# Result tables strictly in turn, and a GpSimd lead of gathers that shrinks from seven to three

## The chip, the cores and the metric

The kernel runs on one core of a Trainium2 chip. The metric is the device time of one execution in microseconds (us). Three runs of the kernel before are given below.

## What is computed

The input is 32 sequences of 64 tokens with 256 features. A layer norm and a cross attention that mixes features (a softmax over a 256 by 256 matrix for each sequence) come first, with a residual. Then comes a mixture of 64 experts, of which each token takes 8, with room for 128 tokens in an expert:

```python
out = jnp.einsum('bde,bse->bsd', attn, v)
...
xe = jnp.zeros((E, CAP, d), x.dtype).at[se, pos].set(xf[tok], mode='drop')
h = jax.nn.silu(jnp.einsum('ecd,edi->eci', xe, gate_proj)) * jnp.einsum('ecd,edi->eci', xe, up_proj)
ye = jnp.einsum('eci,eid->ecd', h, down_proj)
contrib = jnp.where(valid[:, None], ye[se, posc], 0.0) * flat_w[order][:, None]
out = jnp.zeros((m, d), x.dtype).at[tok].add(contrib)
...
x = x + _L0_xattn_ref(_layernorm(x, axis=-1), ctx_2048, ctx_2048)
x = x + _L0_ffn_ref(_layernorm(x, axis=-1), L0_ffn_router_weight, L0_ffn_gate_proj, L0_ffn_up_proj, L0_ffn_down_proj)
```

All of it is float32.

## The kernel before

The first 103 us do the attention and the router. They write three tables to HBM: `table` (one row of 320 numbers per token: the normalised features and the router's shares), and two result tables `sum0` and `sum1`. `sum0` starts as the attention's output, `sum1` as zeros. They also make `index`, which holds the tokens of each expert.

Then come the 64 experts, one pass of 128 token slots each. In this text G(e) is the gather of expert e: one indirect DMA on GpSimd's queue that brings 128 rows of `table` to `xe` (line 367). S(e) is its scatter: one indirect DMA with an add, on the same queue, that adds the expert's output `ye` to 128 rows of a result table (line 379). Between them lie, for each expert, TensorE transposes of `xe` (line 741), a copy on ScalarE (604), the gate and up products on TensorE (755), Silu on ScalarE (609), the product `h` on VectorE (527), a transpose of `h` (748), a copy of it on VectorE (521), the down product on TensorE (733) and a copy of it to `ye` on ScalarE (599).

These engines run in steps. In step s TensorE does, in this order: the down product of expert s-3, the transposes of `xe` of expert s (which wait for G(s)), the transpose of `h` of expert s-2, and the gate and up products of expert s-1. So the down product of expert e stands behind the transposes of expert e+2 in TensorE's queue, and so behind the landing of G(e+2). ScalarE copies `ye` of expert e once S(e-4) has landed, since `ye` has four buffers (line 598).

GpSimd's order is written out by hand. First come seven gathers (LEAD = 7), then, for each e, G(e+7) and S(e), until the gathers end. S(e) waits for `ye` of e, and for the scatter before it into the same table, since two that add to one row must not overlap (lines 373 to 378). Even experts go to `sum0`, odd ones to `sum1`, but the last, S(63), goes to `sum0` as well.

SyncE's queue does the plain DMAs. Once the scatters into a table have landed it loads that table to SBUF, in eight pieces of 256 KB (line 282). The adds of the two tables on VectorE (536) follow piece by piece, each as soon as both pieces are there, and then the eight stores of the output (286). `sum1`, whose last scatter is S(61), is loaded first; `sum0` after S(63).

Of the kernel before, what the change touches and what calls it, by code (L numbers as in the profile page):

```python
# [13 lines left out]
EXPERTS, INNER, TOPK = 64, 96, 8  # L14
# [2 lines left out]
RING = 4  # L17
XRING = 8
LEAD = 7
SUMS = 2  # L20
GROUP = 2
EARLY = GROUP * TILES
# [23 lines left out]
def build(nc, tok, wgu, wd, wr, out):  # L46


    table = nc.dram_tensor("table", [TOKENS + P, ROW], F32, kind="Internal").ap()
    sums = [nc.dram_tensor(f"sum{n}", [TOKENS + P, D], F32, kind="Internal").ap() for n in range(SUMS)]  # L50
    out_rows = out.rearrange("b s d -> (b s) d")

    with ExitStack() as ctx:
# [3 lines left out]
        def sem(name):  # L57
            return ctx.enter_context(nc.semaphore(name))
# [69 lines left out]
        span = TOKENS // P * D  # L128
        last = [flat_w[:, n * span:(n + 1) * span] for n in range(SUMS)]

# [62 lines left out]
        gathered = [sem(f"gathered{r}") for r in range(XRING)]  # L193
        scattered = [sem(f"scattered{n}") for n in range(SUMS)]
        xeT_ready, xeT_copied, gu_ready, sg_ready, h_ready = map(sem, (
# [31 lines left out]
        @block.sync  # L227
        def _(sp):
            def load(t):
                sp.dma_start(tok_sb[:, t, :], tok[t * P:(t + 1) * P, :]).then_inc(tok_loaded[t], 16)  # L230

            def keep(t):

                sp.wait_ge(x1_ready, t + 1)
                sp.dma_start(sums[0][t * P:(t + 1) * P, :], x1[:, t, :]).then_inc(x1_stored, 16)

            def publish(t):

                sp.wait_ge(shares_ready, t + 1)
                sp.wait_ge(row_ready, t + 1)  # L240
                sp.dma_start(table[t * P:(t + 1) * P, :], row[:, t % RING, :]).then_inc(row_stored[t % RING], 16)

            def weights(e, count, loaded):
                w = e % SLOTS
                sp.dma_start(wgu_sb[:, w:w + count, :], wgu[:, e:e + count, :]).then_inc(loaded, 16)
                sp.dma_start(wd_sb[:, w:w + count, :], wd[:, e:e + count, :]).then_inc(loaded, 16)

            for t in range(4):
                load(t)
            sp.dma_start(wr_sb[:, :, :], wr).then_inc(wr_loaded, 16)  # L250
            for t in range(4, FETCH):
                load(t)
            sp.wait_ge(zeros_set, 1)

            sp.dma_start(table[TOKENS:TOKENS + P, :], zeros[:, :]).then_inc(zeros_stored, 16)
            sp.dma_start(sums[0][TOKENS:TOKENS + P, :], zeros[:, 0:D]).then_inc(zeros_stored, 16)
            sp.dma_start(sums[1].rearrange("(a p) d -> p a d", p=P),
                         zeros[:, 0:D].unsqueeze(1).broadcast_to([P, TOKENS // P + 1, D])
                         ).then_inc(zeros_stored, 16)

            for t in range(TILES):
                if t + FETCH < TILES:
                    load(t + FETCH)
                weights(t * GROUP, GROUP, weights_loaded)
                keep(t)
                if t >= 1:
                    publish(t - 1)
            publish(TILES - 1)

            for j in range(LATES):  # L270

                sp.wait_ge(ye_copied, LATE_STEP * j + LATE)
                weights(EARLY + j * LATE, LATE, late_loaded[j])

            sp_last = [s.rearrange("(p a) d -> p (a d)", p=P) for s in (a[0:TOKENS, :] for a in sums)]
            out_view = out_rows.rearrange("(p a) d -> p (a d)", p=P)
            w = span // LAST
            for n in reversed(range(SUMS)):

                sp.wait_ge(scattered[n], 16 * SCATTERS[n])  # L280
                for c in range(LAST):
                    sp.dma_start(last[n][:, c * w:(c + 1) * w], sp_last[n][:, c * w:(c + 1) * w]
                                 ).then_inc(last_loaded[c], 16)
            for c in range(LAST):
                sp.wait_ge(last_added, c + 1)
                sp.dma_start(out_view[:, c * w:(c + 1) * w], last[0][:, c * w:(c + 1) * w]).then_inc(out_stored, 16)
            sp.wait_ge(out_stored, 16 * LAST)

        @block.gpsimd
        def _(pool):  # L290
# [72 lines left out]
            def gather(e):  # L363
                r = e % XRING
                if e >= XRING:
                    pool.wait_ge(h_ready, e - XRING + 1)
                pool.indirect_dma_start(xe[:, r, :], None, table,  # L367
                                        bass.IndirectOffsetOnAxis(ap=index[:, e:e + 1], axis=0)
                                        ).then_inc(gathered[r], 16)

            def scatter(e):


                n = e % SUMS if e < EXPERTS - 1 else 0
                pool.wait_ge(ye_copied, e + 1)
                if e >= SUMS:

                    pool.wait_ge(scattered[n], 16 * (e // SUMS if e < EXPERTS - 1 else SCATTERS[0] - 1))
                pool.indirect_dma_start(sums[n], bass.IndirectOffsetOnAxis(ap=index[:, e:e + 1], axis=0),  # L379
                                        ye[:, e % RING, :], None, compute_op=ALU.add  # L380
                                        ).then_inc(scattered[n], 16)
# [5 lines left out]
            pool.wait_ge(x1_stored, 16 * TILES)  # L387
            for e in range(LEAD):
                gather(e)
            for e in range(EXPERTS):  # L390
                if e + LEAD < EXPERTS:
                    gather(e + LEAD)
                scatter(e)
            for n in range(SUMS):
                pool.wait_ge(scattered[n], 16 * SCATTERS[n])

# [365 lines left out]

CONSTS = 8
ZEROS = 3
SCATTERS = (EXPERTS // SUMS + 1, EXPERTS // SUMS - 1)
KEY_BITS = KEY.bit_length() - 1
SCALE = float(D) ** -0.5

# [23 lines left out]
```

## Time and profile before

| | |
|---|---|
| median of 3 runs | 336.41 us (335.49 to 336.87) |
| profiled execution, its own time | 334.66 us |
| its span from the first to the last instruction | 332.9 us |
| first gather, first scatter, last scatter start | 103.7, 114.5, 312.5 us |
| busy in the span: TensorE, weight loads | 214.0, 152.0 us |
| VectorE, ScalarE, GpSimd | 130.3, 133.0, 222.3 us |

The profiled execution is 1.75 us below the median; 1.8 us of its time lie outside its span. In the timeline each row is one instruction or a few alike: its start, its length, engine, line, operation, output and inputs, and in brackets how long the engine was idle before it and what ended that. In the chain of waits each row is a piece of the path that ended last; a piece named DMA is the time from a transfer's issue to its landing. The granted clock is a share: 1.0 is 2.4 GHz, 0.5 is 1.2 GHz.

### The profile page before, as it was taken

The numbers are of one execution on the slowest core, as the hardware profiler recorded it, in microseconds if no ns is written. First come the engines' busy times: TensorE is split into PE (matmuls) and PEld (weight loads), VectorE is DVE, ScalarE is ACT, GpSimd is POOL, SyncE is SP. The second block draws the span as 40 slices with busy tenths as digits, with TensorE's granted clock in tenths as the row PEclk, the third lists the DMA queues.
The fourth block names the chain that finished last, engine by engine and source line by source line (L and its number), as shares of the span: only waits on it lengthen the run. The fifth ranks groups of instructions, "written<-read, shape, count | busy, mean of one in ns | idle before, by whom it ended". The sixth has DMA issues, their size and how long they took to land.

```text
span 332.9 us, 4686 instructions
## 1 busy us (share of the span) xinstructions
PE 214.0 (64%) x1177; PEld 152.0 (46%) x1177; DVE 130.3 (39%) x465; ACT 133.0 (40%) x434; POOL 222.3 (67%) x274
## 2 busy tenths in 40 slices
PE   7688999999763996864657566666566657451000
PEld 3355555555541784743546444645454445340000
DVE  2779999999981132121112112121111212120023
ACT  2578989888761452232222222322322222220000
POOL 7457565666444788878878888787887888876200
PEclk9999999999975599599677979597987998997555
DMA  7997768464542489667777866767777465555968
GB/s 244 388 375 261 237 232 250 134 193 136 187 128 66 114 188 207 135 132 162 170 159 165 164 158 130 136 160 158 165 176 155 93 99 88 100 68 63 277 200 311
DMA packets 33498, 57.95 MB, mean 174 GB/s; under 512 B 4288, under 2 KB 19136, under 8 KB 33472
## 3 DMA queue, kind: packets, MB, share of 16 engines
q1 hardware_dynamic: 21184, 38.77, 37.0%
q0 software_dynamic: 12288, 18.88, 31.3%
q8 instruction: 10, 0.16, 0.2%
q14 instruction: 16, 0.13, 0.1%
HBM read 39.91 MB, written 17.73 MB: 173 GB/s over the span
## 4 chain that ended last, share of the span: by engine, by line
DMA 27%; issue 22%; POOL 20%; DVE 18%; ACT 6%; PE 4%; SPq 1%; DVEq 0%; ACTq 0%; POOLq 0%
DMA sum<-ye,index 24%; POOL xe L367 10%; POOL sum L379 9%; DVE sbias L415 3%; ACT probs L549 2%; DVE chosen L477 2%; DMA wgu_sb<-sum 2%; DVE expert_hot L483 2%; ACT xeT L604 1%; DVE h L527 1%; DVE stats L424 1%; DVE tok_sb L429 1%; DVE slot_hot L470 1%; DMA tok_sb<-in_tok 1%; DVE p_marked L455 1%
## 5 line engine op out<-in xcount | busy, mean ns | idle before, releaser
L379 POOL DMA_INDIRECT sum<-ye,index x64 | 100.8, 1575 | 27.3 <-issue 17.7
L367 POOL DMA_INDIRECT xe<-table,index x64 | 63.1, 986 | 24.2 <-issue 13.7
L741 PE MATMUL ps<-ident,xe 128*128 128x128 f32 x128 | 31.7, 336 | 68.3 <-DMA xe<-table,index 68.0
L599 ACT ACTIVATE ye<-ps 128x256 f32<-128x256 f32 x64 | 24.6, 384 | 125.6 <-DMA sum<-ye,index 121.9
L527 DVE SCALAR_TENSOR_TENSOR h<-ps,xe,sg 128x96 f32<-128x96 f32 x64 | 20.4, 318 | 114.8 <-ACT sg L609 114.8
L755 PE MATMUL ps<-wgu_sb,xeT 128*128 128x192 f32 x256 | 64.6, 384 | 0.0
L741 PEld LDWEIGHTS ps<-ident,xe 128*128 128x128 f32 x128 | 17.3, 165 | 90.5 <-DMA xe<-table,index 81.8
L755 PEld LDWEIGHTS ps<-wgu_sb,xeT 128*128 128x128 f32 x256 | 49.9, 229 | 0.2
L733 PE MATMUL ps<-wd_sb,hT 96*128 96x256 f32 x128 | 45.0, 437 | 0.4 <-DVE hT L521 0.4
L521 DVE COPY hT<-ps 96x128 f32<-96x128 f32 x64 | 18.3, 286 | 43.5 <-PE ps L748 43.5
L549 ACT ACTIVATE probs<-ps,sbias 128x256 f32<-128x256 f32 x64 | 29.5, 473 | 4.6 <-DVE sbias L415 4.2
L604 ACT ACTIVATE xeT<-ps 128x256 f32<-128x256 f32 x64 | 24.2, 378 | 7.2 <-PE ps L741 7.0
L733 PEld LDWEIGHTS ps<-wd_sb,hT 96*128 96x128 f32 x128 | 25.5, 224 | 1.2 <-DVE hT L521 0.6
L294 POOL TENSOR_SCALAR ve<-mv 128x1 f32<-128x1 f32 x32 | 8.1, 254 | 22.7 <-DVE mv L432 20.2
L748 PE MATMUL ps<-ident,h 128*96 128x128 f32 x64 | 20.6, 322 | 3.1 <-DVE h L527 2.8
L609 ACT ACTIVATE sg<-ps 128x96 f32<-128x96 f32 x64 | 16.3, 255 | 13.8 <-PE ps L755 13.6
L692 PE MATMUL ps<-ones 128*128 128x384 f16 x84 | 20.5, 348 | 0.0
L344 POOL TENSOR_TENSOR vT<-tok_sb,srec 128x256 f32<-128x256 f32 x16 | 14.8, 922 | 8.6 <-DVE srec L465 8.6
L415 DVE TENSOR_REDUCE sbias<-ps 128x4 f32<-128x1024 f32 x16 | 19.5, 1218 | 2.5 <-PE ps L623 2.4
L677 PE MATMUL ps<-expert_tok,slot_hot 128*128 128x64 f16 x128 | 18.0, 298 | 3.0 <-ACT expert_tok L580 3.0
L296 POOL TENSOR_TENSOR rstd<-ve,neg_half 128x1 f32<-128x1 f32 x32 | 17.7, 552 | 2.7
L636 PE MATMUL ps<-probs,vT 128*64 128x256 f32 x128 | 17.3, 392 | 2.3 <-POOL vT L344 1.4
(77 smaller groups left out, 289.0 us busy)
## 6 DMA issues: line engine op xcount, KB each, us to landing
wgu_sb<-in_wgu SPq DMA_DIRECT2D x32, 384.0 KB, 3.6
tok_sb<-in_tok SPq DMA_DIRECT2D x16, 384.0 KB, 5.4
wd_sb<-in_wd SPq DMA_DIRECT2D x32, 192.0 KB, 4.6
wgu_sb<-sum SPq DMA_DIRECT2D x16, 256.0 KB, 5.4
table<-row SPq DMA_DIRECT2D x16, 160.0 KB, 1.8
sum<-zeros SPq DMA_DIRECT2D x1, 2176.0 KB, 12.0
sum<-tok_sb SPq DMA_DIRECT2D x16, 128.0 KB, 3.9
out_x<-wgu_sb SPq DMA_DIRECT2D x8, 256.0 KB, 4.4
```

Source lines behind the costliest of these rows:

```text
L367: pool.indirect_dma_start(xe[:, r, :], None, table, bass.IndirectOffsetOnAxis(ap=index[:, e:e + 1], axis=0)).then_inc(gathered[r], 16)
L379: pool.indirect_dma_start(sums[n], bass.IndirectOffsetOnAxis(ap=index[:, e:e + 1], axis=0), ye[:, e % RING, :], None, compute_op=ALU.add). ...
L415: dve.reduce_max(sbias[:, a1, :], scores_ps(a1).rearrange("p b (c d) -> p (b c) d", c=DC), axis=AX.X, negate=True).then_inc(sbias_ready, 1)
L527: dve.scalar_tensor_tensor(h[:, a, :], gu_ps(a)[:, INNER:2 * INNER], xe[:, r, D + e:D + e + 1], sg[:, a, :], ALU.mult, ALU.mult).then_inc( ...
L549: act.activation(probs[:, a, n * D:(n + 1) * D], scores_ps(a)[:, n // DC, (n % DC) * D:(n % DC + 1) * D], ACT.Exp, bias=sbias[:, a, n:n + ...
L599: act.activation(ye[:, r, :], ye_ps(a), ACT.Copy).then_inc(ye_copied, 1)
L604: act.activation(xeT[:, a, :], xeT_ps(a), ACT.Copy).then_inc(xeT_copied, 1)
L692: pe.matmul(spin_ps, ones[:, :], ones[:, :].unsqueeze(1).broadcast_to([P, SPIN_COLS // P, P]), start=False, stop=False)
L733: pe.matmul(ye_ps(a), hT[:, a, :], wd_sb[:, e % SLOTS, :], start=True, stop=True).then_inc(ye_ready, 1)
L741: mm = pe.transpose(xeT_ps(a)[:, c * P:(c + 1) * P], xe[:, r, c * P:(c + 1) * P], ident[:, :])
L748: pe.transpose(hT_ps(a), h[:, a, :], ident[:, :]).then_inc(hT_ready, 1)
L755: mm = pe.matmul(gu_ps(a), xeT[:, a, c * P:(c + 1) * P], wgu_sb[:, e % SLOTS, c * 2 * INNER:(c + 1) * 2 * INNER], start=(c == 0), stop=(c ...
```

## The change

Two things change. The last scatter keeps its turn, so S(63) goes to `sum1`, 32 scatters go to each table, and `sum0`, whose last scatter is now S(62), is loaded first. And GpSimd no longer issues a gather before every scatter: before S(11), S(23), S(35) and S(47) the gather is left out, so that each later gather comes one scatter later than it did. The lead of gathers over scatters is 7 up to e = 10, then 6, 5, 4, and 3 from S(48) on.

```diff
+LEAST = 3
+CLOSER = 12
...
-            for n in reversed(range(SUMS)):
+            for n in range(SUMS):
                 sp.wait_ge(scattered[n], 16 * SCATTERS[n])
...
-                n = e % SUMS if e < EXPERTS - 1 else 0
+                n = e % SUMS
                 pool.wait_ge(ye_copied, e + 1)
                 if e >= SUMS:
-                    pool.wait_ge(scattered[n], 16 * (e // SUMS if e < EXPERTS - 1 else SCATTERS[0] - 1))
+                    pool.wait_ge(scattered[n], 16 * (e // SUMS))
...
+            ahead = LEAD
             for e in range(EXPERTS):
-                if e + LEAD < EXPERTS:
-                    gather(e + LEAD)
+                if ahead < EXPERTS and not (e % CLOSER == CLOSER - 1 and ahead - e > LEAST):
+                    gather(ahead)
+                    ahead += 1
                 scatter(e)
...
-SCATTERS = (EXPERTS // SUMS + 1, EXPERTS // SUMS - 1)
+SCATTERS = (EXPERTS // SUMS, EXPERTS // SUMS)
```

GpSimd's queue at its end, before: the first row is G(63), the second S(56), and the last two are S(62) and S(63) (xe is the gathered input, sum0 and sum1 the result tables).

```order
L367 DMA xe<-table,index 128x320
L379 DMA sum0<-ye,index 2176x256
L379 DMA sum1<-ye,index 2176x256
L379 DMA sum0<-ye,index 2176x256
L379 DMA sum1<-ye,index 2176x256
L379 DMA sum0<-ye,index 2176x256
L379 DMA sum1<-ye,index 2176x256
L379 DMA sum0<-ye,index 2176x256 x2
```

Behind G(63) stand eight scatters with no gather among them, and the last two go to the same table. The same end of GpSimd's queue after the change, from S(56) to S(63):

```order
L381 DMA sum0<-ye,index 2176x256
L369 DMA xe<-table,index 128x320
L381 DMA sum1<-ye,index 2176x256
L369 DMA xe<-table,index 128x320
L381 DMA sum0<-ye,index 2176x256
L369 DMA xe<-table,index 128x320
L381 DMA sum1<-ye,index 2176x256
L369 DMA xe<-table,index 128x320
L381 DMA sum0<-ye,index 2176x256
L381 DMA sum1<-ye,index 2176x256
L381 DMA sum0<-ye,index 2176x256
L381 DMA sum1<-ye,index 2176x256
```

Four gathers, G(60) to G(63), now stand among the last eight scatters, each one scatter ahead of the next, and the last two scatters go to different tables. SyncE's queue at its end, before:

```order
L282 DMA wgu_sb<-sum1 128x512 [waits scattered1]
L282 DMA wgu_sb<-sum1 128x512 x7
L282 DMA wgu_sb<-sum0 128x512 [waits scattered0]
L282 DMA wgu_sb<-sum0 128x512 x7
L286 DMA out_x<-wgu_sb 128x512 [waits last_added] x8
```

And after it:

```order
L284 DMA wgu_sb<-sum0 128x512 [waits scattered0]
L284 DMA wgu_sb<-sum0 128x512 x7
L284 DMA wgu_sb<-sum1 128x512 [waits scattered1]
L284 DMA wgu_sb<-sum1 128x512 x7
L288 DMA out_x<-wgu_sb 128x512 [waits last_added] x8
```

The two tables have changed places; the wait at the head of the queue is now for S(62), where it was for S(61).

## Rows read from the trace of the kernel before

**Rows 1.** The page: shares of the chain; costliest groups (busy, mean ns, idle before).

```profile
DMA 27%; issue 22%; POOL 20%; DVE 18%; ACT 6%; PE 4%; SPq 1%; DVEq 0%; ACTq 0%; POOLq 0%
...
L379 POOL DMA_INDIRECT sum<-ye,index x64 | 100.8, 1575 | 27.3 <-issue 17.7
L367 POOL DMA_INDIRECT xe<-table,index x64 | 63.1, 986 | 24.2 <-issue 13.7
...
L599 ACT ACTIVATE ye<-ps 128x256 f32<-128x256 f32 x64 | 24.6, 384 | 125.6 <-DMA sum<-ye,index 121.9
```

**Rows 2.** Timeline, GpSimd alone: start us, us, line, operation, idle before.

```profile
266.23 0.99 POOL L367 DMA_INDIRECT xe<-table,index  x1 [0.30 <-DVE h L527]
267.52 1.58 POOL L379 DMA_INDIRECT sum<-ye,index  x1 [0.30 <-issue]
...
291.63 0.99 POOL L367 DMA_INDIRECT xe<-table,index  x1 [0.30 <-DVE h L527]
292.92 1.58 POOL L379 DMA_INDIRECT sum<-ye,index  x1 [0.30 <-issue]
294.80 1.55 POOL L379 DMA_INDIRECT sum<-ye,index  x1 [0.30 <-issue]
```

**Rows 3.** Chain of waits at the end: start us, us, what.

```profile
297.46 3.85 DMA sum<-ye,index
...
302.05 3.93 DMA sum<-ye,index
...
306.71 5.06 DMA sum<-ye,index
...
312.50 5.34 DMA sum<-ye,index
...
320.12 5.94 DMA wgu_sb<-sum
```

**Rows 4.** Timeline, SyncE and VectorE at the end.

```profile
307.77 13.73 SPq L282 DMA_DIRECT2D wgu_sb<-sum  x16
...
320.74 1.43 DVE L536 TENSOR_TENSOR wgu_sb<-wgu_sb 128x512 f32<-128x512 f32 x2 [20.40 <-DMA wgu_sb<-sum]
321.54 6.92 SPq L286 DMA_DIRECT2D out_x<-wgu_sb  x8
```

**Rows 5.** Answer on line 367: issue to landing of the gathers.

```profile
DMA to landing us min/median/max: 2.8/3.0/5.8
```

**Rows 6.** Timeline, TensorE, last expert, clock at 1.0.

```profile
294.54 0.44 PE L741 MATMUL ps<-ident,xe 128*128 128x128 f32 x2 [1.50 <-DMA xe<-table,index]
...
295.62 0.60 PE L733 MATMUL ps<-wd_sb,hT 96*128 96x256 f32 x2
```

**Rows 7.** Timeline, first scatter: the last wait is for ye.

```profile
112.72 1.06 PE L733 MATMUL ps<-wd_sb,hT 96*128 96x256 f32 x2
...
113.82 0.38 ACT L599 ACTIVATE ye<-ps 128x256 f32<-128x256 f32 x1 [0.60 <-PE ps L733]
...
114.48 1.63 POOL L379 DMA_INDIRECT sum<-ye,index  x1 [0.85 <-ACT ye L599]
```

**Rows 8.** Timeline, TensorE, clock at 0.5.

```profile
250.20 0.69 PE L741 MATMUL ps<-ident,xe 128*128 128x128 f32 x2
...
252.18 1.06 PE L733 MATMUL ps<-wd_sb,hT 96*128 96x256 f32 x2
```

**Rows 9.** Windows: stretch, busy us by engine, granted clock, DMA share, GB/s.

```profile
200.00:254.00 54.00, 35.09 (x157) 27.77 (x158) 10.58 (x35) 14.28 (x52) 43.07 (x34) 0.84 0.70 148
254.00:302.00 48.00, 26.44 (x134) 19.44 (x132) 9.35 (x31) 12.31 (x45) 37.54 (x29) 0.96 0.59 101
...
311.00:316.00 5.00, 0.00 (x0) 0.00 (x0) 0.00 (x0) 0.00 (x0) 1.55 (x1) 0.50 1.05 363
319.00:322.00 3.00, 0.00 (x0) 0.00 (x0) 1.22 (x2) 0.00 (x0) 0.00 (x0) 0.50 0.95 287
326.00:331.00 5.00, 0.00 (x0) 0.00 (x0) 2.03 (x3) 0.00 (x0) 0.00 (x0) 0.50 1.04 400
```

## The prediction

> **What bounds the kernel now.** I read the chain of waits first. It ends in scatters, the load of a result table and the last adds, and before that it is GpSimd's and that engine's DMAs [rows 1]. The costliest groups say the same: 64 scatters of 1.575 us and 64 gathers of 0.986 us, with idle time before them that is mostly "issue" [rows 1]. GpSimd's own timeline shows why. In the middle of the experts a gather takes 0.99 us, the next instruction starts 0.30 later, a scatter takes 1.58, and again 0.30 [rows 2]. So a gather holds a slot of 1.29 us, a scatter one of 1.88, an expert 3.17, and GpSimd never waits. ScalarE's copy of ye idles 121.9 us for scatters [rows 1], but that is idle time ahead of a full engine and costs nothing.
>
> That ends at 291.63 with G(63). From S(56) at 292.92 on [rows 2] only scatters are left, and they no longer follow at 1.88: S(56) starts at 292.92, S(58) at 297.46, S(60) at 302.05, S(62) at 306.71 [rows 2, 3]. Each waits for the scatter before it into its table, some 3.9 us to land and 0.7 us from the landing to its start. S(63) goes to the same table as S(62), waits for it, starts at 312.50 and lands 5.34 later, at 317.84 [rows 3]. By then sum1 has been loaded (first issue at 307.77, beside S(62) and S(63)). The load of sum0 begins at 317.85; the first add stands at 320.74 [rows 4], and the span ends at 332.9.
>
> **What the change moves.** Number and kind of all instructions stay. Each left-out gather moves GpSimd's later scatters ahead by one slot of 1.29, and the four slots come back as gathers before S(57) to S(60). Without any new wait S(60) would have the same 64 gathers and four more scatters in front of it than S(56) had: 292.92 + 4 x 1.88 = 300.44, against 302.05 before. That is the gain from filling the tail: 1.6 us.
>
> **What it costs: the wait for ye.** ye of expert e needs G(e+2) landed, since the down product of e stands behind the transposes of e+2 in TensorE's queue. At a lead of l GpSimd issues G(e+2) some 1.29 + (l - 2) x 3.17 before S(e): 17.1 us at seven, 14.0 at six, 10.8 at five, 7.6 at four, 4.5 at three. What is needed I call L, from the start of G(e+2) to the start of S(e):
> - from a gather's start to its transposes: 3.05 us. The median landing is 3.0 and the shortest 2.8 [rows 5]; G(63), which TensorE waited for, took from 291.63 to 294.54, 2.91 [rows 2, 6].
> - from the transposes to the end of the down product behind them: 294.54 to 295.62 + 0.60, 1.68 us with the clock at 1.0 [rows 6]; 250.20 to 252.18 + 1.06, 3.04 us at 0.5 [rows 8].
> - ScalarE's copy: 0.04 later, 0.38 long, and 0.28 from its end to the scatter that waited for it, which I read from S(0): 114.20 to 114.48 [rows 7]. It is the only row in which a scatter waited for ye alone; S(58) waited 0.7 after a landing, but there the wait is another one.
>
> So L is 5.43 at the full clock and 6.79 at half. Leads of seven to four have room for both. The lead of three has not: 4.46. Then S(e) stands back until ye comes, and as G(e+3) stands before S(e) and behind S(e-1), G(e+3) starts 1.88 after S(e-1). Followed from S(48) on, that gives every second scatter a wait, and a pair of experts takes L + 1.88 where it took 6.34. There are six pairs from S(48) to S(60). Behind S(e) only the next gather queues, so the wait goes on into the next pair, and nothing later gives it back.
>
> Clock: in 254 to 302 us it was granted 0.96 on average, in 200 to 254 us 0.84 [rows 9], so 8% and 32% of the time at half. I take 15%, nearer to the stretch in question: L = 5.43 + 0.15 x 1.36 = 5.64. A pair takes 7.52, 1.18 more, six pairs 7.1. S(60) comes at 300.44 + 7.1 = 307.5, against 302.05.
>
> At the full clock L runs from 5.30 (with the 2.91 above) to 5.43; with 30% at half it is 5.84. The wait over six pairs is then 5.0 to 8.3.
>
> The Trainium skill, page "TensorE: Matmul & The Clock Gate", Part 1, speaks against the change here: the clock is throttled by default and only activity releases it. A TensorE that waits longer for each gather would by that rule fall to 1.2 GHz more often; that would make it the first rival below. The trace is undecided: the stretch with more time at half is the earlier one, in which TensorE was busier.
>
> **The end.** G(63) starts 1.29 before S(60), at 306.2; S(61) waits for its landing and ye: 306.2 + 5.64 = 311.9. ye of 62 and 63 follow within the scatters' slots, as TensorE has no more gathers to wait for. S(62) starts 1.88 later, 313.7, against 306.71. It should land in 3.9, as S(60) did in 3.93, and not in 5.06 [rows 3], since no table is loaded beside it any more: 317.6, against 311.77. Strict turns let S(63) start at 315 to 317, not behind S(62)'s landing, so it drops off the path. What is late next is the loads. Before, one table was loaded while S(62) and S(63) were under way, and only one remained. Now both loads, 4.2 MB, start when S(62) lands, and each add needs its piece of the second table. Before, 21.1 us lay between that landing and the end. After, from two sides:
> - at least 19.5: 4.2 MB at the 363 GB/s of the first table's load, 2.1 MB of stores at 400 [rows 9], together 16.8, and 2.2 from the first issue to the first data (320.74 - 317.85, less 0.7 of transfer) and some 0.5 at the close;
> - at most 22.6: the first table at 287 GB/s, as sum0 was loaded [rows 9], 7.3 after 2.2, the first piece of the second 0.9 later, and from there the 12.2 us that lay between the first add and the end (320.74 to 332.9).
>
> Neither row is nearer, so I take the middle, 21.0. The span ends at 317.6 + 21.0 = 338.6, 5.7 later than 332.9. So turns that save the wait of S(63), 4 us, give back nearly all of it, because the load that was hidden behind S(63) is hidden no longer.
>
> The sum is made on the profiled execution, 334.66 us with a span of 332.9. It lies 1.75 below the median of 336.41; I add the difference to the median: 342.1 us.
>
> **The rivals.**
> - *Half clock from S(48) on.* L = 6.79, a pair 8.67, six pairs 14.0 more and 0.4 at S(48); S(60) at 314.8, S(61) at 320.3, S(62) lands at 326.1, end at 347.1: 350.6 us. For it: the longer waits, and the half clock that the trace shows in every part of the experts. Against it: the 0.96 of the last 48 us [rows 9].
> - *Faster: the lead of three suffices.* If ye came within 4.46 us of G(e+2), GpSimd would never wait: S(60) at 300.44, S(61) at 303.6, S(62) at 305.5, landed at 309.4, end at 330.4: 333.9 us. With w the wait per pair, L - 4.46, the same end as before needs S(62) at 308.0, that is 300.44 + 6 (L - 4.46) + L + 0.59 = 308.0, L = 4.8. Against it: the shortest landing of 64 gathers, 2.8 [rows 5], and the rest at full clock, 2.38, make 5.2. For it: these rows come from gathers that fly beside a scatter, and with GpSimd waiting there are fewer in flight.
> - *No change.* L at 5.2 to 5.3 with the full clock, and the end at 19.5: S(62) lands at 315.2, end at 334.7, 1.8 later: 338.2, just over the edge of what can be told from none.
>
> That the code does not do what it says I give nothing: the built order has the four gaps and the two tables in turn.
>
> **How the numbers follow.** Forecast 0.68, with a range of its own from 338.2 to 345 (5.84 for L and 22.6 at the end give 8.8 more). Half clock 0.12, faster 0.09, no change 0.11. About 0.5%, 1.7 us, is what a measurement of this kernel can tell from no change. So slower 0.80, same 0.11, faster 0.09. The range from 337 to 349 leaves out the faster case, part of no change and part of half clock.
>
> **What would show it.** Right: the scatters' group has idle time "ACT ye" of 6 to 10 us in all, in every second scatter from S(49) on, and none before; S(47) starts near 259.2, four slots of 1.29 ahead of 264.35, one cycle before S(48) [rows 2]; S(61) waits longest; S(63) starts before S(62) has landed; SyncE issues 16 loads in a row, and the first add comes some 10 us after the first of them. Wrong: GpSimd's 3.17 us go on to S(60); or waits at leads of four or five; or a first add within 6 us of S(62)'s landing.

## The result and the profile after

The changed kernel takes 351.62 us (median of 4, 349.3 to 355.88) against 335.95 us of the kernel before in the same measurement. The ratio is 1.0447 with a 95% interval of 1.0371 to 1.0523: slower by some 15 us, above my range. The profiled execution is the slowest of the four (355.88), and the interval goes by the other three, 349.3 to 352.5; I read its sizes beside those of two runs of the shrinking lead alone, below.

On its page the groups that answer to [rows 1] read (busy, mean ns, idle before and what ended most of it):

```profile
L381 POOL DMA_INDIRECT sum<-ye,index x64 | 100.7, 1574 | 44.7 <-ACT ye L604 26.5
...
L369 POOL DMA_INDIRECT xe<-table,index x64 | 64.4, 1006 | 24.2 <-issue 17.4
...
L604 ACT ACTIVATE ye<-ps 128x256 f32<-128x256 f32 x64 | 24.6, 384 | 44.9 <-DMA sum<-ye,index 25.3
```

The scatters' idle time is now mostly a wait for ye: some 26.5 us, where in [rows 1] it was issue. ScalarE's copy of ye, which idled 121.9 us for scatters, idles 25.3 for them: the two engines have changed roles. Here is GpSimd's timeline from S(47) on (start, length, line, idle before; every row from 271.51 on is a scatter):

```profile
268.11 1.55 POOL L381 DMA_INDIRECT sum<-ye,index  x1 [1.30 <-DMA sum<-ye,index]
269.97 1.02 POOL L369 DMA_INDIRECT xe<-table,index  x1 [0.30 <-issue]
271.51 1.57 POOL L381 DMA_INDIRECT sum<-ye,index  x1 [0.53 <-ACT ye L604]
...
280.15 1.57 POOL L381 DMA_INDIRECT sum<-ye,index  x1 [1.85 <-ACT ye L604]
...
288.76 1.57 POOL L381 DMA_INDIRECT sum<-ye,index  x1 [1.79 <-ACT ye L604]
...
297.49 1.57 POOL L381 DMA_INDIRECT sum<-ye,index  x1 [1.84 <-ACT ye L604]
...
306.16 1.58 POOL L381 DMA_INDIRECT sum<-ye,index  x1 [0.31 <-issue]
...
314.79 1.57 POOL L381 DMA_INDIRECT sum<-ye,index  x1 [0.56 <-ACT ye L604]
...
323.21 1.58 POOL L381 DMA_INDIRECT sum<-ye,index  x1 [0.30 <-ACT ye L604]
328.01 1.55 POOL L381 DMA_INDIRECT sum<-ye,index  x1 [3.21 <-ACT ye L604]
330.08 1.55 POOL L381 DMA_INDIRECT sum<-ye,index  x1 [0.52 <-ACT ye L604]
332.59 1.55 POOL L381 DMA_INDIRECT sum<-ye,index  x1 [0.96 <-DMA sum<-ye,index]
```

S(48) stands at 271.51, S(50) at 280.15, S(52) at 288.76, S(54) at 297.49, S(56) at 306.16, S(58) at 314.79, S(60) at 323.21: a pair of experts takes 8.4 to 8.7 us, where it took 6.34. Up to S(55) the odd scatters between them stand back too (idle before S(53): 1.10 us), where I had expected it of every second one. From S(48) to S(60) it is 51.7 us, against 34.5 before. One step of the chain of waits in that stretch shows what a pair consists of:

```profile
285.95 3.03 DMA xe<-table,index
...
289.02 0.69 PE ps L746 x2
289.71 0.21 PE ps L753
289.93 1.28 PE ps L760 x4
291.20 0.87 PE ps L738 x2
...
292.10 0.39 ACT ye L604
...
292.75 0.45 POOL sum L381
```

G(55) starts at 285.95 and lands 3.03 later; the transposes of `xe` follow, the transpose of `h`, the gate and up products, the down product of expert 53 behind them, ScalarE's copy at 292.10, and S(53) at 292.75. From the gather to that scatter it is 6.80 us. The clock in this stretch (busy us of TensorE, weight loads, VectorE, ScalarE, GpSimd; then granted clock, DMA share, GB/s):

```profile
271.50:323.20 51.70, 34.39 (x108) 26.21 (x108) 7.25 (x24) 12.23 (x36) 31.05 (x24) 0.57 0.41 69
```

It was granted 0.57, where the stretch in [rows 9] had 0.96. The end of the span, which answers to [rows 4]:

```profile
333.94 8.29 SPq L284 DMA_DIRECT2D wgu_sb<-sum  x16
344.07 5.34 DVE L541 TENSOR_TENSOR wgu_sb<-wgu_sb 128x512 f32<-128x512 f32 x8 [13.85 <-DMA wgu_sb<-sum]
344.79 4.98 SPq L288 DMA_DIRECT2D out_x<-wgu_sb  x8
```

Sixteen loads are issued in a row from 333.94, as S(62) has landed; the first add stands at 344.07, and the eight adds follow without a gap. The span ends at 354.2, 20.3 us after that landing, where it was 21.1. S(63) started at 332.59, before S(62) had landed.

Not all of the loss lies behind S(48). S(47) starts at 268.11, 3.8 us later than before, although four slots of 1.29 had been taken out ahead of it. So 9 us went before the lead of three began. The first gather started 1.5 us late; in the runs below it lies between 103.5 and 105.9 us, in kernels that don't differ ahead of it, so this is chance. Another 2.6 us went at S(4), S(6) and S(32), which waited for the scatter two before them (S(2) and S(4) took 6.02 and 6.67 us to land); no gather is left out ahead of the first two nor beside the third, so this is not the change. Without the late start and these three waits S(48) comes 5.0 us later than four whole slots of 1.29 would have it; in the two traces of the shrinking lead alone it is 4.9 and 5.4. These 5 us show in waits of two kinds, and in slots that became a little longer (last section). The first comes right where a gather is left out, here at S(12), in the chain of waits:

```profile
149.40 5.31 DMA sum<-ye,index
...
155.44 0.42 POOL sum L381
```

S(10) takes 5.31 us to land, as some scatters did before too. With a gather left out S(12) follows S(10) after 5.05 and not 6.34 us, so it now waits for that landing, 1 us; S(24) the same. (The 26.5 us above count these two as waits for ye, since a copy of ye, of expert 14 and not 12, ended just before S(12) started; it had waited for the same landing.) In the other two traces S(12) waits as long, S(24) not at all. S(35) and S(47), before which gathers are left out too, wait 0.4 and 1.0 us here. The second kind is a wait for ye at a lead of four, S(38):

```profile
230.55 5.31 DMA xe<-table,index
...
235.91 0.69 PE ps L746 x2
236.60 0.21 PE ps L753
236.81 1.28 PE ps L760 x4
238.09 0.85 PE ps L738 x2
```

G(40) takes 5.31 us to land, not 3.0, and the transposes behind it run at the half clock.

### The profile page after: what moved, and what is told of

The parts are those of the page before. It is cut to its first block, busy times and chain, and to the rows that moved or that the text cites. A ratio compares the mean times of both kernels' runs of the same rounds, so it can differ in the third digit from the quotient of the medians.

```text
span 354.2 us, 4686 instructions
## 1 busy us (share of the span) xinstructions
PE 232.2 (66%) x1177; PEld 164.7 (47%) x1177; DVE 130.2 (37%) x465; ACT 141.1 (40%) x434; POOL 223.5 (63%) x274
## 4 chain that ended last, share of the span: by engine, by line
DMA 24%; issue 23%; POOL 18%; DVE 17%; PE 11%; ACT 4%; SPq 1%; DVEq 0%; POOLq 0%; ACTq 0%
DMA sum<-ye,index 12%; DMA xe<-table,index 9%; POOL xe L369 9%; POOL sum L381 8%; PE ps L760 4%; DVE sbias L420 3%; ACT probs L554 2%; PE ps L738 2%; DVE chosen L482 2%; PE ps L746 2%; DMA wgu_sb<-sum 2%; DVE wgu_sb L541 2%; DVE expert_hot L488 1%; DVE stats L429 1%; DVE tok_sb L434 1%
## 5 line engine op out<-in xcount | busy, mean ns | idle before, releaser
L381 POOL DMA_INDIRECT sum<-ye,index x64 | 100.7, 1574 | 44.7 <-ACT ye L604 26.5
L746 PE MATMUL ps<-ident,xe 128*128 128x128 f32 x128 | 34.6, 362 | 82.0 <-DMA xe<-table,index 82.0
L369 POOL DMA_INDIRECT xe<-table,index x64 | 64.4, 1006 | 24.2 <-issue 17.4
L760 PE MATMUL ps<-wgu_sb,xeT 128*128 128x192 f32 x256 | 71.4, 416 | 0.0
L760 PEld LDWEIGHTS ps<-wgu_sb,xeT 128*128 128x128 f32 x256 | 55.9, 254 | 0.3
L738 PE MATMUL ps<-wd_sb,hT 96*128 96x256 f32 x128 | 49.9, 480 | 0.4 <-DVE hT L526 0.4
L532 DVE SCALAR_TENSOR_TENSOR h<-ps,xe,sg 128x96 f32<-128x96 f32 x64 | 20.3, 318 | 78.8 <-ACT sg L614 78.8
L604 ACT ACTIVATE ye<-ps 128x256 f32<-128x256 f32 x64 | 24.6, 384 | 44.9 <-DMA sum<-ye,index 25.3
L738 PEld LDWEIGHTS ps<-wd_sb,hT 96*128 96x128 f32 x128 | 29.3, 250 | 1.1 <-DVE hT L526 0.6
L753 PE MATMUL ps<-ident,h 128*96 128x128 f32 x64 | 22.1, 346 | 2.2 <-DVE h L532 1.9
L697 PE MATMUL ps<-ones 128*128 128x384 f16 x84 | 21.4, 360 | 0.0
L420 DVE TENSOR_REDUCE sbias<-ps 128x4 f32<-128x1024 f32 x16 | 19.5, 1218 | 2.5 <-PE ps L628 2.4
L641 PE MATMUL ps<-probs,vT 128*64 128x256 f32 x128 | 18.2, 408 | 2.3 <-POOL vT L346 1.4
```

Of the source, the lines that this page charges most:

```text
L369: pool.indirect_dma_start(xe[:, r, :], None, table, bass.IndirectOffsetOnAxis(ap=index[:, e:e + 1], axis=0)).then_inc(gathered[r], 16)
L420: dve.reduce_max(sbias[:, a1, :], scores_ps(a1).rearrange("p b (c d) -> p (b c) d", c=DC), axis=AX.X, negate=True).then_inc(sbias_ready, 1)
L532: dve.scalar_tensor_tensor(h[:, a, :], gu_ps(a)[:, INNER:2 * INNER], xe[:, r, D + e:D + e + 1], sg[:, a, :], ALU.mult, ALU.mult).then_inc( ...
L604: act.activation(ye[:, r, :], ye_ps(a), ACT.Copy).then_inc(ye_copied, 1)
L697: pe.matmul(spin_ps, ones[:, :], ones[:, :].unsqueeze(1).broadcast_to([P, SPIN_COLS // P, P]), start=False, stop=False)
L738: pe.matmul(ye_ps(a), hT[:, a, :], wd_sb[:, e % SLOTS, :], start=True, stop=True).then_inc(ye_ready, 1)
```

## The experiments

The theory after the result: the loss is the wait for ye at the lead of three, and it is that large since TensorE's clock is at half for much of that stretch. The rivals: the end, where both loads now wait for S(62); the left-out gathers themselves; the flights of gathers and scatters. Each diff stands against the changed kernel.

**Strict turns alone.** The lead stays at seven.

```diff
-LEAST = 3
+LEAST = 7
```

> Strict turns alone: the lead of gathers stays at seven. Theory (the loss is the wait for ye at the lead of three, at half clock; the end gives a little): S(62) starts as before near 306.7 and lands in 3.9 near 310.6; the end follows 20.3 us later, as in the changed kernel: 2 us faster than before, near 334. Rival (the end with both loads behind S(62) is what lost): 3 us or more slower than before. If the whole wait of S(63) came back: 4 to 5 us faster.

334.47 us against 335.93, ratio 0.9977 (0.9948 to 1.0007). The chain of waits at its end:

```profile
306.63 3.73 DMA sum<-ye,index
...
310.37 0.33 SPq L284
...
314.12 6.44 DMA wgu_sb<-sum
...
320.58 5.33 DVE wgu_sb L541 x8
```

S(62) starts at 306.63 as before, lands in 3.73 and not in 5.06 [rows 3], since no load flies beside it, and the end (330.7) follows 20.3 later. In the traces that is 2.2 us before the end of the kernel before; in the timed runs it is less, and the interval reaches 1. Either way the rival falls: the end is not what lost. And the 4 us that S(63) had waited did not come back, since the load that was hidden behind it no longer is.

**The shrinking lead alone**, with the old tables.

```diff
-            for n in range(SUMS):
+            for n in reversed(range(SUMS)):
...
-                n = e % SUMS
+                n = e % SUMS if e < EXPERTS - 1 else 0
...
-                    pool.wait_ge(scattered[n], 16 * (e // SUMS))
+                    pool.wait_ge(scattered[n], 16 * (e // SUMS if e < EXPERTS - 1 else SCATTERS[0] - 1))
...
-SCATTERS = (EXPERTS // SUMS, EXPERTS // SUMS)
+SCATTERS = (EXPERTS // SUMS + 1, EXPERTS // SUMS - 1)
```

> The shrinking lead alone, with the old tables: S(63) into sum0, sum1 loaded first. Theory: all of the loss and more, since S(63) again waits for S(62): pairs of experts take 8.67 us from S(48) to S(60), and the time is 2 us above the changed kernel, near 353. Rival (the end is what lost): near 336, as before.

352.32 us, ratio 1.0485 (1.0435 to 1.0534). The whole loss is in the lead. Its window from S(48) to S(60):

```profile
269.20:319.70 50.50, 29.99 (x110) 22.78 (x111) 7.26 (x24) 12.20 (x36) 31.09 (x25) 0.70 0.41 71
```

50.5 us at a clock of 0.70. The same kernel in another run:

> One more look at the shrinking lead alone, whose pairs at the lead of three are to be read a second time. Theory: from S(48) to S(60) some 50 to 52 us, the granted clock near 0.6 there, as in the first look; 352. Rival (the half clock was chance): a mean clock of 0.9 there, S(48) to S(60) in 44 us, 346.

349.95 us, and S(48) to S(60) in 48.0 us, 2 below what I had named. The window around it, up to 318 us:

```profile
268.00:318.00 50.00, 29.61 (x117) 22.29 (x117) 7.54 (x25) 12.83 (x38) 32.26 (x25) 0.73 0.43 72
```

The clock is 0.73 (0.72 from S(48) to S(60) alone): it was not chance that the clock fell, though how far it falls differs from run to run.

**A least lead of four.**

```diff
-LEAST = 3
+LEAST = 4
```

> The changed kernel with a least lead of four. Theory: four leaves 7.6 us for the 6.8 that half clock needs, so there is no wait for ye until S(61); S(60) near 300.4, S(62) near 305 to 306, end 3 to 4 us before the kernel before: near 333. Rival (the left-out gathers in the middle cost it, by the scatters that then follow each other too closely): three quarters of the loss remains, near 347.

337.17 us, ratio 1.0023 (0.999 to 1.0055). Nearly the whole loss is gone, but the gain of 3 us is not there: the theory held that four leaves room, and it doesn't. The timeline around S(42), where SyncE issues the weights of two experts at 240.75:

```profile
240.75 0.33 SPq L247 DMA_DIRECT2D wgu_sb<-in_wgu  x1
...
241.53 1.02 POOL L369 DMA_INDIRECT xe<-table,index  x1 [0.30 <-issue]
...
246.58 0.69 PE L746 MATMUL ps<-ident,xe 128*128 128x128 f32 x2 [3.61 <-DMA xe<-table,index]
...
249.66 0.38 ACT L604 ACTIVATE ye<-ps 128x256 f32<-128x256 f32 x1 [0.60 <-PE ps L738]
...
250.31 1.57 POOL L381 DMA_INDIRECT sum<-ye,index  x1 [1.37 <-ACT ye L604]
```

G(44) starts at 241.53 beside that load, and TensorE gets to its transposes at 246.58, 5.05 later, at the half clock. The down product of 42 stands behind them, and behind it the copy of ye: the one at 249.66 is that of expert 42. S(42) has waited 1.37 us when it starts at 250.31, 8.8 after G(44), where a lead of four leaves 7.6. S(45) and S(48) wait in the same way, each for a gather that took about 5 us to land beside such a load. At the full clock, 1.36 less, S(42) would have come 7.4 after its gather, and with a landing in 3 us 6.8, by this sum in time either way. So at a lead of four it takes a late landing and the half clock together.

**The clock held up.** Four matmuls on ones, which nobody reads, stand ahead of the transposes of each expert from 46 on.

```diff
                     e, a, r = s, s % 2, s % XRING
+                    if s >= 46:
+                        for _ in range(4):
+                            pe.matmul(spin_ps, ones[:, :],
+                                      ones[:, :].unsqueeze(1).broadcast_to([P, SPIN_COLS // P, P]),
+                                      start=True, stop=True)
                     pe.wait_ge(gathered[r], 16 * (e // XRING + 1))
```

> The changed kernel with four matmuls on ones ahead of the transposes of each expert from 46 on; their result is read by nobody. Theory (the wait is long since the clock is at half): the granted clock stays at 1.0 there, L falls to 5.4, a pair takes 7.3 us and not 8.67, and the time is near 340. Rival (the wait is long for another reason, landings or queues): pairs stay at 8.6 us whatever the clock, near 351.

345.51 us (339.55 to 347.5); the runs lie too far apart for an interval, but they lie below all those of the changed kernel. Its window from S(48) to S(60), and GpSimd's wait for ye in the whole span (us, times, longest):

```profile
268.80:313.50 44.70, 29.09 (x157) 20.27 (x156) 7.26 (x24) 12.20 (x36) 31.08 (x25) 0.96 0.47 80
```

```profile
POOL sum L381 <- ACT ye L604: 12.3, 16, 2.4
```

At a clock of 0.96 the twelve experts take 44.7 us, 7 less than in the changed kernel and 5.8 and 3.4 less than in the two runs of the shrinking lead alone, and the scatters still wait for ye. Five of the six pairs take 7.15 to 7.25, as expected; one, from S(50) to S(52), in which the clock fell to half in this run too, takes 8.63. So the clock made about 7 of the 17 us by which this stretch of the changed kernel is longer than before. The other 10 are not all wait: the four gathers now stand in this stretch, and with no wait at all it takes 38.4 us (the other order of a step, below), 3.9 more than before. The wait at the full clock, or nearly, makes the remaining 6.3. The time came down less far than to 340, for S(48) itself came late in this run as well, at 268.8.

Over these runs the time from S(48) to S(60) follows the clock. With a half-clock share of 2 x (1 - clock), L = 5.43 + 1.36 x share and six pairs of L + 1.88:

| | granted clock | L | six pairs | measured |
|---|---|---|---|---|
| clock held up | 0.96 | 5.54 | 44.5 | 44.7 |
| lead alone, other run | 0.73 | 6.16 | 48.2 | 48.0 |
| lead alone | 0.70 | 6.25 | 48.8 | 50.5 |
| changed kernel | 0.57 | 6.60 | 50.9 | 51.7 |

**Another order of a step.** The lead of three stays, but the down product of expert s-2 goes ahead of the transposes of expert s, on ScalarE its copy likewise. ye of e then needs G(e+1), not G(e+2).

```diff
             def step_e(s, ok):
...
-                if ok(3):
-                    e, a = s - 3, (s - 3) % 2
-                    pe.wait_ge(hT_copied, e + 1)
...
-                    pe.matmul(ye_ps(a), hT[:, a, :], wd_sb[:, e % SLOTS, :], start=True, stop=True
...
-                if ok(0):
...
-                        mm = pe.transpose(xeT_ps(a)[:, c * P:(c + 1) * P], xe[:, r, c * P:(c + 1) * P], ident[:, :])
                 if ok(2):
...
                     mm.then_inc(gu_ready, 1)
+                if ok(2):
+                    e, a = s - 2, (s - 2) % 2
+                    pe.wait_ge(hT_copied, e + 1)
...
+                if ok(0):
...
+                        mm = pe.transpose(xeT_ps(a)[:, c * P:(c + 1) * P], xe[:, r, c * P:(c + 1) * P], ident[:, :])
```

On ScalarE the Silu of s-1 goes first, and then the copies of ye(s-2) and xeT(s).

> The changed kernel with another order of a step on TensorE and ScalarE: the down product of expert s-2 now stands ahead of the transposes of expert s, so that ye of e needs G(e+1) and no longer G(e+2). The lead of three then leaves 7.6 us. Theory (the wait is that of the down product behind the gather two experts later): no waits for ye from S(48) to S(60) beyond single ones, cycle of 3.2 us, and the time near 336: the two left-out gathers at S(12) and S(24) still cost a us each. Rival (the lead of three costs by the gathers' or scatters' own flights): near 351 as the changed kernel.

334.99 us, ratio 0.9993 (0.9959 to 1.0027). The loss of 15 us is gone at the same lead, with the same gathers and scatters in the same order. Window from S(48) to S(60), and the wait for ye in the whole span:

```profile
266.40:304.80 38.40, 23.99 (x106) 16.29 (x107) 6.95 (x23) 11.57 (x34) 31.08 (x25) 0.91 0.54 93
```

```profile
POOL sum L381 <- ACT ye L609: 4.3, 8, 1.3
```

38.4 us, 3.20 for each expert, no wait, and a clock of 0.91. The rival, the flights of gathers and scatters, falls.

**Its control**, the kernel before with this order of a step.

> Control: the kernel before with the same other order of a step, lead of seven and old tables. Theory: GpSimd's cycle of 3.17 us sets the pace, so the order of the step changes nothing: 335 to 337. If it is faster or slower by over 2 us, the run with the new order at lead three has to be read against it.

334.31 us, ratio 0.9991 (0.9958 to 1.0023). At a lead of seven the order changes nothing that can be told.

**Left out late.** Strict turns, and three gathers left out only behind the last weight loads.

```diff
-LEAST = 3
-CLOSER = 12
+LEFT_OUT = (50, 53, 56)
...
-                if ahead < EXPERTS and not (e % CLOSER == CLOSER - 1 and ahead - e > LEAST):
+                if ahead < EXPERTS and e not in LEFT_OUT:
```

> Strict turns, and three gathers left out late, before S(50), S(53) and S(56), after the last weight load: the lead falls to four only there. Theory (four suffices where no weight load delays the gathers, and a left-out gather costs nothing where scatters land in 3.8): S(60) near 300.5, S(62) near 305, end 20.3 after its landing: 3 to 4 us faster than before, near 332.5. Rival (a lead of four waits at half clock in any place): S(60) no earlier than 302, time as with strict turns alone, 334.5, or above.

332.72 us, ratio 0.991 (0.9875 to 0.9946): faster by just under 1%, and the time is the one expected. Its steps were not. GpSimd's timeline from S(59) on:

```profile
299.99 1.58 POOL L380 DMA_INDIRECT sum<-ye,index  x1 [0.30 <-issue]
302.12 1.55 POOL L380 DMA_INDIRECT sum<-ye,index  x1 [0.56 <-ACT ye L603]
304.29 1.55 POOL L380 DMA_INDIRECT sum<-ye,index  x1 [0.61 <-ACT ye L603]
306.56 1.55 POOL L380 DMA_INDIRECT sum<-ye,index  x1 [0.72 <-DMA sum<-ye,index]
308.74 1.55 POOL L380 DMA_INDIRECT sum<-ye,index  x1 [0.63 <-issue]
```

S(60) comes at 302.12 and S(62) at 306.56, no earlier than with strict turns alone (306.63), not at 300.5 and 305. The first gather of this run started 1.3 us later than in the trace of the kernel before, and S(60) and S(61) waited some for ye. So in the trace only part of the gain is to be seen: counted from its first gather, S(62) comes 1.6 us earlier than with strict turns alone.

**Left out late, with the other order of a step.**

> The late shrink to four with strict turns, and the other order of a step, in which ye of e needs G(e+1) only. Theory: the waits for ye that S(60) and S(61) had with the old order go, S(62) comes near 305 where it came at 306.6, and the time is 1 us below that of the late shrink alone, near 331.7. Rival (the end is set by the scatters that wait for each other's landing, whatever ye does): the same 332.7.

331.75 us, ratio 0.9859 (0.981 to 0.9908), the fastest of all. The same rows of it:

```profile
300.25 1.58 POOL L380 DMA_INDIRECT sum<-ye,index  x1 [0.30 <-issue]
302.13 1.56 POOL L380 DMA_INDIRECT sum<-ye,index  x1 [0.30 <-issue]
304.74 1.55 POOL L380 DMA_INDIRECT sum<-ye,index  x1 [1.05 <-DMA sum<-ye,index]
306.62 1.55 POOL L380 DMA_INDIRECT sum<-ye,index  x1 [0.33 <-issue]
309.15 1.55 POOL L380 DMA_INDIRECT sum<-ye,index  x1 [0.98 <-DMA sum<-ye,index]
```

The waits for ye are gone, but S(61) and S(63) now wait about 1 us for the landing of the scatter two before them, and S(62) comes at 306.62, as late as before the order was changed. The first gather started later here, though, at 105.77 against 104.97: counted from it S(62) comes 0.7 us earlier, 0.55 of which arises at S(0), which with this order does not wait for ye. From S(48) to S(62) the two kernels take 37.6 and 37.8 us, so for the end the trace sides with the rival. The medians differ by the 1 us expected, but the intervals of the two kernels overlap and they were not timed in one set, so whether the order adds to the late shrink stays open.

## Why the prediction was wrong

**What bounds the kernel now**: right. GpSimd's cycle of 3.17 us sets the pace: the control with another order of a step stayed at 0.9991.

**The mechanism of the loss**: right. At the lead of three the scatters wait for ye, since the down product of e stands behind the transposes of e+2; moved ahead of them, the loss was gone. L was 6.80 at the half clock in the chain above, where I had 6.79; with the clock held up a pair took 7.15 to 7.25, an L of about 5.3, where I had 5.30 to 5.43. Of the signs that I named, S(61) did wait longest, S(63) started before S(62) had landed, 16 loads went out in a row and the first add came 10 us after the first of them; but the waits for ye came to some 26 us and not 6 to 10, they stood at a lead of four as well, and S(47) started at 268.11 and not at 259.2.

**The step that failed: "I take 15%", the share of the half clock from S(48) to S(60).** It was some 55 to 85% there (clocks of 0.57 to 0.73). I read it from a stretch of the kernel before, which had another rhythm: 3.17 us for each expert, where the change makes it 4.0 to 4.3. With L of 6.16 to 6.60 six pairs take 48.2 to 50.9 and not 45.1; the three traces measured 48.0, 50.5 and 51.7, so 3 to 6.6 us more than I had, of the 9.5 by which I was too low. My first rival, half clock from S(48) on, names this part of what happened; I gave it 0.12 and let my range end at 349, below its 350.6. That this figure is so near the median is in part luck: the clock was not wholly at half, and the rival has nothing of what went ahead of S(48). The page "TensorE: Matmul & The Clock Gate" of the Trainium skill, Part 1, says that activity releases the throttle; where the trace of before was undecided, these runs agree with it in one point: with work put into TensorE's waits the clock was 0.96 where it had been 0.57 to 0.73. That GpSimd's waits alone decide it they do not show: over S(48) to S(60) it was 0.91 with no waits in the other order of a step, but also 0.79 and 0.82 in the two kernels with gathers left out late, where hardly any scatter waited. What else sets it stays open.

**A second step that failed: "Leads of seven to four have room for both."** Four had not. I took 3.05 us from a gather's start to its transposes, from the median, while [rows 5] shows a longest landing of 5.8. At a lead of seven a late gather costs nothing; at four, 5.05 beside a weight load made L 8.8 against 7.6. GpSimd waited there 1.4 us in the changed kernel, at S(38), 1.7 and 2.4 in the two runs of the shrinking lead alone, and 3.2 in the kernel with a least lead of four, at S(42), S(45) and S(48); the 0.30 that lies ahead of every instruction is not counted.

**A third: a left-out gather moves all later scatters ahead by 1.29.** By 0.3 only at S(12), and in the profiled execution at S(24), since the scatter two before had not landed. These two steps and the longer slots below are why S(47) was not early: they made S(48) about 5 us later than in my sum, about as much as was added from there to S(60).

**The end**: the mechanism was right, the size a little high, 20.0 to 20.7 us with strict turns where I had 21.0 and bounds of 19.5 and 22.6. Strict turns alone gave no more than 2 us, as worked out. The rival "faster" fell with the landings: no gather came early enough for an L below 4.8.

## What to carry to other kernels

A lead in a queue has to be judged by the latest landing and the slowest clock that the trace shows, not by medians: what a long lead hides is just what a short one will expose. A clock read from a stretch holds for the rhythm of that stretch; where a change makes TensorE wait, work out the sum at the half clock first. And where a wait comes from the order in an engine's queue, moving one instruction ahead of it (the down product here, with its copy) can stand in for a longer lead: the lead of three then took 334.99 us, against 335.61 of the kernel before with its seven.

## What was not expected of the hardware

A gather's median duration went from 0.987 to 1.012 us from the first left-out gather on: in the changed kernel, in that with a least lead of four, and in that with the other order of a step at lead three; in the kernel with gathers left out late the gathers ahead of that kept 0.99 and those behind took 1.02. Where none was left out it stayed at 0.987. GpSimd's cycle is then 3.20 and not 3.17 us, about 1.3 us over 50 experts. Why is open; it was not tried.
